# A longer row ring, a reordered second routing and a spread first scatter in an adaLN block with attention scan and mixture of experts

**Profile.** The page is one execution under the profiler, slowest core; times in us unless marked ns, Lnnn a source line. Parts: engine busy times, 40 slices in busy tenths (PEclk is TensorE's granted clock), DMA queues, the critical chain, the costliest instruction groups (busy, mean ns, idle before and its releaser), DMA issues.

```text
span 954.7 us, 12017 instructions
## 1 busy us (share of the span) xinstructions
PE 711.2 (74%) x3910; PEld 536.3 (56%) x3910; DVE 607.1 (64%) x876; ACT 279.3 (29%) x663; POOL 666.2 (70%) x509
## 2 busy tenths in 40 slices
PE   6479999978878889888765677665457925869991
PEld 4368776646556555455444455333247915869991
DVE  4466899999999999999877866955554200000006
ACT  3132332222222222222212111111126612445551
POOL 5939799999999988888854654687731677535442
PEclk9598999999999998889987677777778976979996
DMA  9910011111111111111010100011131624656676
GB/s 263 161 44 23 23 45 45 45 44 45 46 43 35 36 43 45 45 44 45 7 35 3 37 27 19 27 45 44 43 94 54 169 74 135 174 146 176 182 217 239
DMA packets 56515, 73.14 MB, mean 77 GB/s; under 512 B 7156, under 2 KB 32804, under 8 KB 56456
## 3 DMA queue, kind: packets, MB, share of 16 engines
q1 hardware_dynamic: 50728, 62.76, 24.0%
q0 software_dynamic: 4544, 9.38, 2.8%
q10 hardware_dynamic: 1184, 0.24, 0.1%
HBM read 34.72 MB, written 16.66 MB: 54 GB/s over the span
## 4 chain that ended last, share of the span: by engine, by line
DVE 39%; PE 30%; POOL 11%; issue 10%; DMA 6%; ACT 4%; SPq 1%; ACTq 0%; POOLq 0%; DVEq 0%
DVE terms L1328 10%; PE ps_h L960 9%; DVE score L1268 8%; PE ps_h L1089 5%; PE ps_v L971 5%; PE ps_y L1100 5%; POOL sorted_h L635 4%; DVE ps_y L1274 4%; POOL prod L595 3%; DVE terms L1333 3%; DMA prod<-sorted_h 3%; POOL q_sb L604 1%; DVE ps_y L1315 1%; DVE z L1304 1%; DMA left<-ident_row 1%
## 5 line engine op out<-in xcount | busy, mean ns | idle before, releaser
L960 PE MATMUL ps_h<-terms,eye 128*128 128x512 f32 x480 | 249.7, 676 | 101.6 <-DVE terms L1328 101.5
L595 POOL TENSOR_TENSOR prod<-left,keys 128x768 f32<-128x768 f32 x160 | 286.6, 1817 | 20.1 <-DMA left<-ident_row 16.0
L960 PEld LDWEIGHTS ps_h<-terms,eye 128*128 128x128 f32 x480 | 99.3, 218 | 225.8 <-issue 214.1
L1328 DVE TENSOR_TENSOR terms<-att,ps_v 128x1024 f32<-128x1024 f32 x120 | 139.0, 1212 | 32.4 <-PE ps_v L971 32.2
L1268 DVE TENSOR_REDUCE score<-prod 128x48 f32<-128x1536 f32 x80 | 137.1, 1744 | 33.5 <-POOL prod L595 33.5
L604 POOL TENSOR_TENSOR q_sb<-left,z 128x512 f32<-128x512 f32 x80 | 99.7, 1268 | 77.8 <-DVE z L1304 77.7
L648 POOL DMA_INDIRECT back_y<-prod,back_row x78 | 77.3, 991 | 104.6 <-ACT prod L874 81.2
L818 ACT ACTIVATE z_sq<-ps_h 128x512 f32<-128x512 f32 x80 | 47.8, 597 | 287.4 <-PE ps_h L960 287.4
L1440 DVE TENSOR_TENSOR v_sb<-v_sb,q_sb 128x1024 f32<-128x1024 f32 x4 | 4.9, 1227 | 188.3 <-DMA q_sb<-back_y 188.3
L971 PEld LDWEIGHTS ps_v<-w_scan,both_t 128*128 128x128 f32 x640 | 83.3, 206 | 22.5 <-issue 14.1
L1089 PE MATMUL ps_h<-rows_t,w_now 128*128 128x128 f32 x624 | 88.0, 287 | 5.4 <-DMA w_now<-in_L_ffn_w_dram 5.4
(11 more groups left out here) (189 smaller groups left out, 925.6 us busy)
## 6 DMA issues: line engine op xcount, KB each, us to landing
w_now<-in_L_ffn_w_dram SPq DMA_DIRECT2D x78, 256.0 KB, 2.9
left<-q_sb SPq DMA_DIRECT2D x36, 224.0 KB
prod<-sorted_h SPq DMA_DIRECT2D x18, 260.0 KB, 3.5
sorted_h<-terms SPq DMA_DIRECT2D x2, 1300.0 KB, 21.8
sorted_h<-terms SPq DMA_DIRECT2D x2, 1235.0 KB, 19.7
x_sb<-in_L_attn_x_dram SPq DMA_DIRECT2D x4, 512.0 KB, 6.3
v_sb<-back_y SPq DMA_DIRECT2D x4, 512.0 KB, 5.2
q_sb<-back_y SPq DMA_DIRECT2D x4, 512.0 KB, 6.9
```

What stands on the lines that cost most here:

```text
L595: tt(prod[:, n % 2, :, l], l4[:, :, l:l + 1, :].to_broadcast([P, J, KEYS, HD]), keys[:], ALU.mult).then_inc(pool_prod, 1)
L960: last = nc.tensor.matmul(ps_h[:, half], eye[:], terms[:, half * J // 2:(half + 1) * J // 2, :, m], start=(m == 0), stop=(m == KEYS - 1))
L1328: last = tt(terms[:, :, :, m], att[:, s, :, :, m:m + 1].to_broadcast([P, J, LANES, HD]), v4[:, :, 1 + m:2 + m].to_broadcast([P, J, LANES, ...
```

**Timings so far.**

- time, median of 3: 951.66 us
- profiled execution, its own time: 956.54 us
- its span: 954.7 us
- mean granted TensorE clock: 0.86
- TensorE busy: 711.2 us (74%)
- VectorE busy: 607.1 us (64%)
- ScalarE busy: 279.3 us (29%)
- GpSimd busy: 666.2 us (70%)

**Reference program.**

```python
# x [4, 1024, 128]; mod = silu(c) @ wmod gives six rows of 128 per batch: sa, ca, ga, sb, cb, gb
h = layernorm(x) * (1 + ca) + sa
q, v = h @ W_up.T, h @ W_v.T
W = U @ Vt                       # of svd(W_scan_raw): its polar factor
d = 1
while d < 1024:                  # 10 levels
    q = combine(shift_by(d, q, identity), q, W)
    d *= 2
x = x + ga * ((q * v) @ W_proj.T)        # |ga|, |gb| at least 0.25
h = layernorm(x) * (1 + cb) + sb
probs = softmax(h @ gate_w)              # 8 experts, the top 2 of each token, weights normalised
x = x + gb * sum(weight_e * (gelu(h @ w1[e]) @ w2[e]))     # F = 512

def combine(left, right, W):     # 4 lanes of 32
    v = (left + right) @ W
    att = softmax(left_lanes . right_lanes / sqrt(32))     # 4 x 4 per token
    return left + rms_norm(att @ v) / (1, 2, 3, 4)
```

**Change tried.** Row buffers: ten chunks instead of four, over both halves of `prod`, with loads three chunks ahead of the block in work. The cast of the row indices goes from GpSimd to ScalarE. Pair 0's 32 scatters go over five stages (6, 6, 7, 7, 6) instead of four of eight, with the tags copied half a batch ahead. Pair 0's routing takes one stage less, its squares are made on VectorE. Pair 1's routing is reordered; VectorE makes the last state; the inverse root is a power on GpSimd instead of Ln and Exp on ScalarE; GpSimd also modulates batch 2. The first two batches' results are fetched and stored inside the second pair's steps (at block 30 and 34). At the start the modulation is copied and adjusted batch by batch, x is waited for by batch, and the gate rows' signs of gb go to VectorE.

```diff
-    CHUNK, BUFFERS = 4, 4
+    CHUNK = 4
-    CHUNKS = -(-BLOCKS // CHUNK)
+    CHUNKS = BUFFERS = -(-BLOCKS // CHUNK)
+    CHUNKS_AHEAD = 3
+    FETCH_AT, STORE_AT = 30, 34
...
-        rows_sb = prod[:, 1].rearrange("p j l m d -> p (j l m d)")[:, 0:BUFFERS * CHUNK * WIDE].rearrange(
+        rows_sb = prod[:].rearrange("p a j l m d -> p (a j l m d)")[:, 0:BUFFERS * CHUNK * WIDE].rearrange(
...
-                for k, i in enumerate(range(0, 2 * SLOTS, SCATTERS)):
-                    put(placed + 1 + k, "scatter_early", pair, i, i + SCATTERS)
+                for n, (start, end) in enumerate(((0, 6), (6, 12), (12, 19), (19, 26), (26, 2 * SLOTS))):
+                    put(placed + 1 + n, "scatter_early", pair, start, end)
                 load_at = STAGES
+                for chunk in range(CHUNKS_AHEAD):
+                    put(load_at, "load", pair * CHUNKS + chunk)
             else:
+                put(at, "finish_own", b1)
+                put(at, "qv_own", b1)
+                put(at, "proj", b0)
+                put(at, "proj_out", b0)
+                put(at, "proj", b1)
+                put(at, "residual", b0)
+                put(at, "squares", b0)
+                put(at, "proj_out", b1)
+                put(at, "variance", b0)
+                put(at, "inverse_power", b0)
+                put(at, "residual", b1)
+                put(at, "modulate_pool", b0)
+                put(at, "steps", 2)
+                put(at, "squares", b1)
+                put(at, "variance", b1)
+                put(at, "inverse_power", b1)
+                put(at, "modulate", b1)
+                put(at, "shift", b0)
+                put(at, "shift_own", b1)
+                put(at, "steps", 3)
+                put(at, "gate", b0)
+                put(at, "steps", 1)
+                put(at, "gate", b1)
+                put(at, "steps", 1)
+                put(at, "choose", pair)
+                put(at, "steps", 2)
+                put(at, "second_exp", pair)
+                put(at, "count", pair)
+                put(at, "weigh", pair)
+                put(at, "place", pair)
+                put(at, "scatter", pair, 0, 2 * SLOTS)
+                put(at, "steps", BLOCKS + 2)
+                load_at = at + 1
...
-                if i % CHUNK == 1 and BUFFERS <= i // CHUNK + 1 < CHUNKS:
-                    put(position, "load", pair * CHUNKS + i // CHUNK + 1)
+                if i % CHUNK == 0 and i // CHUNK + CHUNKS_AHEAD < CHUNKS:
+                    put(position, "load", pair * CHUNKS + i // CHUNK + CHUNKS_AHEAD)
+                if pair == PAIRS - 1 and i == FETCH_AT:
+                    for b in range(B - 2):
+                        put(position, "fetch", b)
+                if pair == PAIRS - 1 and i == STORE_AT:
+                    for b in range(B - 2):
+                        put(position, "final", b)
...
                 if q == 0:
-                    sp.wait_ge(state_ready, STAGES)
+                    sp.wait_ge(summed, 2 * STAGES)
...
+                    if i % J == J // 2 and n + J < 2 * SLOTS:
+                        tag(pair, n + J // 2)
...
                 if k == 0:
-                    pool.wait_ge(rows_in[buf], 16 * (q // BUFFERS + 1))
-                    nc.gpsimd.tensor_copy(back_row[:, buf, 0:n], rows_sb[:, buf, 0:n, C]).then_inc(back_row_ready, 1)
                     pool.wait_ge(back_row_ready, q + 1)
+                    if buf >= EMPTY_CHUNKS:
+
+                        pool.wait_ge(rows_back[buf - EMPTY_CHUNKS], back_count(q - EMPTY_CHUNKS))
...
+            def inverse_power(b):
+
+                pool.wait_ge(pool_done, 3)
+                pool.wait_ge(var_ready, B + b + 1)
+                tt(stat[:, b, 3], stat[:, b, 1], minus_half[:], ALU.pow).then_inc(var_exp, 1)
...
+            adjust(0)
+            adjust(1)
+            pool.wait_ge(shift_in, 2)
+            modulate_early(0, 3)
...
+                    if k == 0:
+                        n = chunk_blocks(q)
+                        act.wait_ge(rows_in[buf], 16 * (q // BUFFERS + 1))
+                        nc.scalar.activation(back_row[:, buf, 0:n], rows_sb[:, buf, 0:n, C],
+                                             ACT.Copy).then_inc(back_row_ready, 1)
...
-                if any(kind == "step" for kind, *_ in beside.get(n, ())):
-
-                    nc.scalar.preload_act_table_set("natural_log_exp_and_others")
...
+            def finish_own(b):
+
+                n = STAGES - 1
+                dve.wait_ge(own_scaled, n + 1)
+                tt(q_sb[:, b], left[:, n % LEFTS], z[:, n % 2], ALU.add).then_inc(last_state_ready, 1)
```

More of the change, by code:

```diff
@@ L48, in adaln_block @@
     LEAD = 10
-    SCATTERS = 8
     assert C == P and J == 8
@@ L66, in adaln_block @@
     EMPTY_BLOCKS = -(-BLOCKS // 2)
-    assert EMPTY_BLOCKS > BUFFERS * CHUNK
+    EMPTY_CHUNKS = EMPTY_BLOCKS // CHUNK
+    assert EMPTY_BLOCKS % CHUNK == 0
     order = []
@@ L218, in adaln_block @@
         arg = ps_y[:, 1, 0:2 * small].rearrange("p (s j l) -> p s j l", s=2, l=LANES)
-        weights_in, polar_in, mod_in, x_in, ident_in, experts_in = (
-            sem(n) for n in ("weights_in", "polar_in", "mod_in", "x_in", "ident_in", "experts_in"))
+        weights_in, polar_in, mod_in, ident_in, experts_in = (
+            sem(n) for n in ("weights_in", "polar_in", "mod_in", "ident_in", "experts_in"))
+        x_in = [sem(f"x_in{b}") for b in range(B)]
         consts, shift_parts, shifts_ready = sem("consts"), sem("shift_parts"), sem("shifts_ready")
@@ L262, in adaln_block @@
         w_out_ready, qv_ready, scaled2_ready, h2_ready = (
-            sem("w_out_ready"), sem("qv_ready"), sem("scaled2_ready"), sem("h2_ready"))
+            sem("w_out_ready"), *([sem(f"{n}{b}") for b in range(B)] for n in ("qv_ready", "scaled2_ready", "h2_ready")))
+        refined, last_state_ready = sem("refined"), sem("last_state_ready")
         lead_ready, second_exp, chosen_ready, place_ready, weight_ready, back_row_ready = (
@@ L298, in adaln_block @@
                 put(at + 1, "residual", b0)
[L299 to L324, removed]
+                put(at + 1, "variance_own", b0)
                 put(at + 1, "inverse_root", b0)
@@ L327, in adaln_block @@
                 put(at + 1, "proj_out", b1)
-                put(at + 1, "modulate", b0)
-                put(at + 1, "shift_own", b0)
-                put(at + 1, "steps", 2)
                 put(at + 2, "residual", b1)
+                put(at + 2, "variance_own", b1)
+                put(at + 2, "inverse_root", b1)
+                put(at + 2, "modulate", b0)
+                put(at + 2, "shift", b0)
                 put(at + 2, "gate", b0)
-                put(at + 2, "squares", b1)
-                put(at + 2, "variance", b1)
@@ L335, in adaln_block @@
[L335 to L338, removed]
-                put(at + 3, "gate", b1)
[L340 to L346, removed]
@@ L347, in adaln_block @@
-            if pair < PAIRS - 1:
-                for k, i in enumerate(range(0, 2 * SLOTS, SCATTERS)):
-                    put(placed + 1 + k, "scatter_early", pair, i, i + SCATTERS)
+                put(at + 3, "modulate", b1)
+                put(at + 3, "shift", b1)
+                put(at + 3, "gate", b1)
+                put(at + 4, "choose", pair)
+                put(at + 4, "second_exp", pair)
+                put(at + 4, "count", pair)
+                placed = at + 5
+                put(placed, "weigh", pair)
@@ L350, in adaln_block @@
+                put(placed, "place", pair)
+                for n, (start, end) in enumerate(((0, 6), (6, 12), (12, 19), (19, 26), (26, 2 * SLOTS))):
+                    put(placed + 1 + n, "scatter_early", pair, start, end)
                 load_at = STAGES
-            else:
[L352 to L357, removed]
+                for chunk in range(CHUNKS_AHEAD):
+                    put(load_at, "load", pair * CHUNKS + chunk)
+            else:
+                put(at, "finish_own", b1)
+                put(at, "qv_own", b1)
+                put(at, "proj", b0)
+                put(at, "proj_out", b0)
[28 more added lines that the diff above has]
+                load_at = at + 1
+                for chunk in range(CHUNKS_AHEAD):
+                    put(load_at, "load", pair * CHUNKS + chunk)
@@ L383, in adaln_block @@
         steps(last, 1, 0, BLOCKS + 2)
-        for b in range(B):
-            put(last + (0 if b < 2 else 1), "final", b)
+        for b in range(B - 2, B):
+            put(last + 1, "fetch", b)
+        for b in range(B - 2, B):
+            put(last + 1, "final", b)
         positions = max(beside) + 1
@@ L412, in run_beside @@
                     does[kind](*of)
-        MEAN_STEP = (0, 1, 6, 7)
-        VAR_STEP = (2, 4, 8, 10)
-        NORM_STEP = (3, 5, 9, 11)
+        MEAN_STEP = (-1, 0, 5, 6)
+        SQUARE_STEP = (0, 1, 7, 8)
+        VAR_STEP = (1, 3, 8, 10)
+        NORM_STEP = (2, 4, 9, 11)
+        GATE_STEP = (7, 12)
+        WEIGHT_STEP = 4
```

(132 more changed lines are left out.)

76 lines of the change are left out of this document (30 added, 46 removed).

**Effect.** Faster: a run takes 5.3% less time than it did.

| | before | after |
|---|---|---|
| time, median | 952.69 us (4 runs) | 902.20 us (4 runs, 901.38 to 904.57) |
| ratio, 95% interval | | 0.9473 (0.9441 to 0.9506) |
| span of the profiled execution | 954.7 us | 900.9 us |
| mean granted TensorE clock | 0.86 | 0.875 |
| TensorE busy | 711.2 us | 709.1 us |

A forecast was written before the change was run, and what follows sets the result against it. TensorE was taken to bound the last third whenever it has rows. Savings of 36 and 2 us in waits, 6 second routing, 4 scan, 7 start and 3 end made 58: 951.7 - 58 = 894 us, 8 in 10 between 880 and 913.

The forecast's parts named there:

- Row waits of 36 us and 2 of 5.4 us for weights go: Last third, from the second routing on: ten buffers and earlier loads save 36 us of row waits, 2 of weight waits.
- GpSimd does not become the limit; it ends at 877 us and TensorE near 883: Second pair: 32 scatters and 71 stores at 1.28 us end at 877; TensorE's last 69 blocks near 883.
- The strongest way to the other side: Gathered GpSimd work costs 0.5 us more per indirect DMA, routing ends 20 us later: 955 us; no separate chance given.
- 6 us in the second routing: Second routing: about 6 us saved by GpSimd's power, VectorE finishing the last state and pair 0's rows arriving earlier.
- Its first reason: Second routing: the power on GpSimd spares ScalarE table loads of 1.28 us; part of about 6 us.
- Its second: Second routing: VectorE finishes the last state itself; part of about 6 us.
- 4 us in the scan, from scatters over five stages: Scan: first pair's scatters of 0.98 us fit the slack of five stages better than four, saving about 4 us.
- 7 us at the start: Start: about 7 us saved where one polar step waited for GpSimd's modulation of batch 0, 2.35 us an operation.
- 3 us at the end, by fetching the first two batches early: End: about 3 us saved as the 7.71 us fetch no longer shares DMA engines with the first two batches.

**Why the prediction was right in its main term and its gain 7.5 us too large.**

The measured time fell from 952.7 to 902.2 us, 50.5 us (ratio 0.9473, 0.9441 to 0.9506); forecast were 58 us and 894. The main cause is the ring of ten row buffers, with its loads three chunks ahead: GpSimd issues 32 scatters in a row and no stores back meanwhile, four buffers ran full under them, and TensorE stood still for 30.1 us. With the old ring put back into the changed kernel the time was 946.8 us, and with the ring alone added to the kernel before it was 914.9, 36.4 us faster.

- **Row waits of 36 us and 2 of 5.4 us for weights go.** Right. The prediction said that four buffers of four blocks run full while GpSimd issues 32 scatters and no stores back. TensorE's waits for sorted rows went from 35.8 us to none; with the old ring 34.3 us came back, 30.6 in one wait. The ring alone brought 36.4 us, and taking it from the changed kernel cost 44.6. TensorE's wait for weights went from 5.4 to 3.7 us, and to nothing with the early fetch of results put back to the end. What the forecast left out is the clock: in 745 to 870 us it was granted at 0.76 and 0.87 before and at 1.00 after. Of TensorE's two levels, 1.2 and 2.4 GHz, groups of eight matmuls took 1.71 us at the lower, right behind the long wait, and 0.89 at the higher. The Trainium skill, "TensorE: Matmul & The Clock Gate", section "What's actually happening", puts the gating down to how busy the array has recently been; this trace agrees, 1.71 us behind a wait of 30.1 us.
- **GpSimd does not become the limit; it ends at 877 us and TensorE near 883.** True of the changed kernel, by a small margin and partly by luck. GpSimd issued the late stores 1.28 us apart without a break until 870 us and waited for TensorE from then on; TensorE's last group began at 881.0 and the last store at 883.3. But a block took TensorE 1.90 us, not 2.0, which is 7 us less over 69 blocks, and the early fetch of the first two batches' results, counted as a gain, held it up by about as much: with the fetch put back to the end, the last group began at 874.0 and the last store at 876.7, with hardly a gap in GpSimd's stores before it. And the step leaves out what keeps GpSimd clear, the cast of the row indices that went to ScalarE. With the ring alone, where GpSimd still cast them, it did become the limit: four stores took 5.8 us instead of 5.1, and the last came at 895.3, 11 us behind TensorE's last group (884.3). The strongest way to the other side, 0.5 us more per indirect DMA, did not come: nearly every one took 0.97 to 0.98 us in both traces.
- **6 us in the second routing.** The size was right: with the old order put back the time was 909.4, 7.2 us more. Its first reason, the power on GpSimd, holds: with Ln and Exp on ScalarE in its place the time was 907.9, 5.7 us more, though the intervals overlap and the traces show only 2.8 us behind the scan, with table loads of 1.28 us before Ln, before Exp and before the next Gelu. Its second, that VectorE finishes the last state, shows in the wait of TensorE for it, 0.7 us instead of 6.0; it was not tried alone. The places of pair 1's rows were ready no sooner behind the scan (49.6 us, against 48.2 in the old order); what counted is that TensorE began the first pair's blocks 8.6 us behind the scan instead of 14.9. That pays only where TensorE sets the end: all of the change but the ring was worth 4.5 us with the old ring and 12.7 with the new one, and of the 12.7 the casts on ScalarE have a part. The Trainium skill, "ScalarE: Activation LUTs", section "What ACT_TABLE_LOAD costs", gives about 1.283 us for a load, which these traces match at 1.28, and about 2.66 us for a whole switch with its drain; here an activation follows 0.02 us behind the load (718.09 + 1.28, next at 719.39), so the measured row decides.
- **4 us in the scan, from scatters over five stages.** This step failed. The scatters did fit better: the last six stages took 123.1 us instead of 133.9. But a fifth scatter stage needs the routing of pair 0 done a stage sooner and its squares on VectorE, and this made the four stages before longer, 103.3 us instead of 93.8. The prediction counted only the second half. With the first pair's routing and scatter slots as before, and only the earlier tags kept, the time was 903.0, no measurable difference. Whether the stage less or the squares cost more was not tried.
- **7 us at the start.** The term was too large. The first scaled state came 7.0 us sooner in the trace of the change, but 4.7 at stage 29. On average over the six traces that have the new start and the two that have the old one, the first state came 5.0 us sooner and stage 29 4.2. The old start was not tried alone.
- **3 us at the end, by fetching the first two batches early.** This step failed in its sign. The early fetch costs: with it put back to the end the time was 898.1 us, 4.2 us less by the medians and 3.0 by the ratios, whose intervals overlap; the stretch from pair 1's first scatter to the end, the only one that the edit touches, took 5.2 us less in the trace. The prediction took the 7.71 us fetch for the price of the end, but from the last store back to the end it took 18.2 us before and 17.6 after, most of it a last transfer, VectorE's six operations of 1.24 us and a store. The early fetch put 2 MB ahead of 256 KB of weights that the next block needed; these took 8.12 us instead of a median of 2.9 in the kernel before, TensorE waited 3.7 us, and the second group of matmuls behind the wait took 2.07 us instead of 1.06. The Trainium skill, "SBUF — State Buffer", section "Can I just issue two DMAs to hit both halves?", says that all of a kernel's DMAs land on the same 16 engines; the trace agrees in so far as the 256 KB took 8.12 us beside the 2 MB. Whether their place in SyncE's queue or the shared engines cost more, no run separates.

So the sum that the runs bear out is about 36 for the ring, 7 for the second routing, 4 for the start, 1 for pair 0 and -4 for the early fetch: 44 of the 50.5 us. The 6.5 us left are the parts that were not tried alone (the casts on ScalarE above all, and the earlier tags) and what the parts give each other: the ring brought 36.4 us where GpSimd then set the end, and 44.6 where the casts were gone from it. The prediction also had a second way to the time and did not compare the two: TensorE's end near 883 us plus the 18.2 us that the kernel before took behind its last store is 901, near the 902.2 measured; the sum of savings gave 894.

**What to carry to other kernels.**

When one engine issues both the writes that fill the next phase and those that free the buffers of this one, size the ring for the whole stretch in which it does only the first; look for the one long wait under that stretch. Then ask which engine comes next: here GpSimd, until its casts were taken away. Sum only up to the engine that then sets the end, ask of every other saving whether it lets that engine start sooner, and hold the sum against that engine's own end plus the tail behind it. A transfer moved ahead is not free because it is early: count what stands behind it in the queue, and before packing side work into fewer stages, count the operations that it puts ahead of the stage's own chain.

**What the runs showed of the hardware.**

A power on GpSimd over 128x8 values took 2.52 and 1.64 us (a rough span). A multiplication of 128x8 values on VectorE, 0.17 us elsewhere, took 2.30 us beside a GpSimd addition of 2.34 us that began 0.06 us before it. VectorE in the kernel after:

```profile
715.77 2.30 DVE L1255 TENSOR_TENSOR stat<-stat 128x8 f32<-128x8 f32 x1 [4.03 <-POOL stat L688]
718.11 0.17 DVE L1257 SCALAR_TENSOR_TENSOR stat<-stat 128x8 f32<-128x8 f32 x1
```

The Trainium skill, "SBUF — State Buffer", section "Who interferes with whom", says that a VectorE instruction with two inputs in SBUF contends with a GpSimd instruction that reads SBUF, and that one of the two blocks until the other is done; this row agrees. So small operations handed to VectorE beside a large one on GpSimd can cost over ten times their own time, here 2.30 us for 0.17.
